# Cross-attention on one core: the order of the matmuls in the tail is changed

### Which function is being tuned?

```python
a = layer_norm(ctx_2048, gamma, beta)                  # (16, 361, 512)
Q, K, V = heads(x @ Wq.T), heads(a @ Wk.T), heads(a @ Wv.T)
scores = einsum('bhtd,bhsd->bhts', Q, K) * 32 ** -0.5  # masked with -inf where the mask is 0
attn = softmax(scores, axis=-1)
out = einsum('bhts,bhsd->bhtd', attn, V).reshape(16, 100, 512) @ Wo.T
return x + tanh(gate) * out
```

### What was edited?

In TensorE's program the first keys' product of batch 15 comes ahead of batch 13's sums, and the first product of values of batch 15 ahead of batch 14's sums. The last sums are a function of their own, issued one group ahead of the last values. The last output of the first three groups goes group by group through the four pieces. On ScalarE the values of chunk 1 are kept ahead of the split of the attention of batches 12 to 14.

```diff
-            def last_values(g):
-
+            def last_sums(g):
                 pe.wait_ge(probs_ready, G * LAST + g + 1)
                 if g == 0:
 
                     pe.wait_ge(attn_scaled, LAST)
+                elif g == 1:
+
+                    pe.wait_ge(v_kept, SC * LAST + 1)
                 for c in range(SC):
...
+
+            def last_values(g):
                 if g == 0:
 
                     pe.wait_ge(v_kept, SC * B)
...
-            def most_out(m):
-
-                if m == 0:
+            def most_out(g):
+
+                if g == 0:
                     pe.wait_ge(attn_lo, G * QN)
                     pe.wait_ge(s_kept, SC * G * B)
-                for g in range(G - 1):
-                    if m == 0:
-                        pe.wait_ge(last_lo, g + 1)
+                pe.wait_ge(last_lo, g + 1)
+                for m in range(DC):
                     split_product(piece_banks[m][:, 0:QCOLS], woh[:, g, out_columns(m)], wol[:, g, out_columns(m)],
                                   attnTh[:, g], attnTl[:, g], g == 0, False)
...
             scores(b, 1)
+            k_projection(LAST, 0)
             probability_sums(b - 1)
-            k_projection(LAST, 0)
             scores(b, 2)
...
             for g in range(G):
                 values(b, g)
+            v_projection(LAST, 0)
             near_sums()
-            v_projection(LAST, 0)
             v_projection(LAST, 1)
             v_projection(LAST, 2)
+
+            last_sums(0)
             for g in range(G):
+                if g < G - 1:
+                    last_sums(g + 1)
                 last_values(g)
-            for m in range(DC):
-                most_out(m)
+            for g in range(G - 1):
+                most_out(g)
             for m in range(DC):
                 rest_out(m)
...
             keep_v(LAST, 0)
+            keep_v(LAST, 1)
             for g in range(G):
                 split_attn_hi(QN - 1, g)
-            keep_v(LAST, 1)
             keep_v(LAST, 2)
```

### What does the profiler show before the change?

The page is one execution under the profiler, slowest core; times in us unless marked ns, Lnnn a source line. Parts: engine busy times, 40 slices in busy tenths (PEclk is TensorE's granted clock), DMA queues, the critical chain, the costliest instruction groups (busy, mean ns, idle before and its releaser), DMA issues.

```text
span 465.1 us, 13013 instructions
## 1 busy us (share of the span) xinstructions
PE 458.1 (98%) x5487; PEld 396.6 (85%) x5487; DVE 374.3 (80%) x646; ACT 333.7 (72%) x573; POOL 116.8 (25%) x71
## 2 busy tenths in 40 slices
PE   9999999899999999999999999999999999999997
PEld 9989978688888888888888888888888888889876
DVE  6387979797998799897869787877978597889872
ACT  4463659979788879787968779787576586759650
POOL 0000015042424222232323141212323231425600
PEclk9999999999999999999999999999999999999999
DMA  8987441432223230605142321212122123101101
GB/s 242 316 253 251 128 129 49 145 87 79 91 70 116 76 111 8 197 3 160 42 137 67 120 84 52 89 52 89 35 67 71 42 69 126 53 20 42 38 1 72
DMA packets 31906, 45.12 MB, mean 97 GB/s; under 512 B 5768, under 2 KB 24024, under 8 KB 31848
## 3 DMA queue, kind: packets, MB, share of 16 engines
q1 hardware_dynamic: 31848, 44.29, 30.5%
HBM read 40.24 MB, written 4.02 MB: 95 GB/s over the span
## 4 chain that ended last, share of the span: by engine, by line
PE 87%; DVE 8%; ACT 2%; issue 1%; POOL 1%; DVEq 0%; POOLq 0%; ACTq 0%
PE ps_w L374 21%; PE ps_w L375 19%; PE ps_w L376 19%; PE ps_s L519 10%; PE ps_av L539 6%; PE ps_av L552 2%; DVE probs L1160 2%; DVE maxima L1151 1%; DVE maxima L1155 1%; PE ps_s L374 1%; PE ps_s L375 1%; PE ps_s L376 1%; PE ps_s L380 1%; DVE q_sb L1160 1%; PE ps_s L416 1%
## 5 line engine op out<-in xcount | busy, mean ns | idle before, releaser
L973 POOL PARTITION_ALL_REDUCE maxima<-maxima x64 | 115.7, 1808 | 303.9 <-DVE maxima L1155 303.9
L765 ACT ACTIVATE probs<-ps_s,key_all 128x400 f32<-128x400 f32 x180 | 110.1, 681 | 38.5 <-PE ps_s L519 38.4
L1160 DVE TENSOR_TENSOR probs<-probs,maxima 128x1200 f32<-128x1200 f32 x60 | 83.5, 1392 | 2.3 <-POOL maxima L973 2.3
L772 ACT ACTIVATE probs<-probs 128x1200 f32<-128x1200 f32 x60 | 72.3, 1205 | 16.8 <-DVE probs L1160 16.5
L519 PEld LDWEIGHTS ps_s<-q_sb,kT 32*128 32x128 f32 (+1 forms) x1536 | 46.1, 179 | 15.0 <-issue 14.3
L519 PE MATMUL ps_s<-q_sb,kT 32*128 32x100 f32 (+1 forms) x1536 | 56.9, 277 | 0.0
L1151 DVE TENSOR_TENSOR maxima<-probs 128x400 f32<-128x400 f32 x60 | 35.3, 588 | 24.3 <-ACT probs L765 23.9
L756 ACT ACTIVATE v_all<-ps_w,key_all 128x512 f32<-128x512 f32 (+1 forms) x47 | 31.9, 680 | 25.6 <-PE ps_w L376 25.6
L374 PE MATMUL ps_w<-wqh,wkh 128*128 128x362 f32 x128 | 43.6, 341 | 0.0
L376 PE MATMUL ps_w<-wqh,wkl 128*128 128x362 f32 x128 | 42.3, 331 | 0.0
L375 PE MATMUL ps_w<-wql,wkh 128*128 128x362 f32 x128 | 41.7, 325 | 0.0
(11 more groups left out here) (176 smaller groups left out, 947.7 us busy)
## 6 DMA issues: line engine op xcount, KB each, us to landing
cT<-in_ctxT SPq DMA_DIRECT2D x32, 361.0 KB, 3.3
ctx_sb<-in_ctx SPq DMA_DIRECT2D x16, 512.0 KB, 3.9
ctx_sb<-in_ctx SPq DMA_DIRECT2D x16, 210.0 KB, 4.4
std_bc<-std_scratch SPq DMA_DIRECT2D x16, 180.5 KB, 3.3
recip_bc<-recip_scratch SPq DMA_DIRECT2D x56, 50.0 KB, 1.9
v_all<-in_xT SPq DMA_DIRECT2D x3, 800.0 KB, 7.3
x_all<-in_xT SPq DMA_DIRECT2D x12, 200.0 KB, 3.3
out_columns_dram<-x_all SPq DMA_DIRECT2D x12, 200.0 KB, 2.6
```

The source lines that it names most:

```text
L765: nc.scalar.activation(probs_of(b)[:, g, c].rearrange("p (j t) -> p j t", j=HG), ps_s[:, :, c * T:(c + 1) * T], ACT.Identity, bias=key_all ...
L772: nc.scalar.activation(probs_of(b)[:, g], probs_of(b)[:, g], ACT.Exp, scale=scale).then_inc(probs_ready, 1)
L973: nc.gpsimd.partition_all_reduce(rowmax[:, g % 2], colmax[:, g % 2], P, bass.bass_isa.ReduceOp.max).then_inc(rowmax_ready, 1)
L1160: nc.vector.tensor_tensor(probs_of(b)[:, g], probs_of(b)[:, g], rowmax[:, g % 2:g % 2 + 1].to_broadcast([P, SC, GT]), ALU.subtract).then_i ...
```

### What were the times without the change?

| what | before |
|---|---|
| median of 3 runs | 467.0 us |
| profiled execution: time, span | 466.89 us, 465.1 us |
| TensorE matmuls (PE) busy | 458.1 us, 98% |
| VectorE (DVE) busy | 374.3 us, 80% |
| ScalarE (ACT) busy | 333.7 us, 72% |
| GpSimd (POOL) busy | 116.8 us, 25% |
| chain that ended last, by engine | PE 87%, DVE 8%, ACT 2% |
| mean granted TensorE clock | 0.999 of full speed |

### Did it help?

| | before | after |
|---|---|---|
| median of 11 runs | 467.0 us | 465.55 us |
| lowest to highest | 466.19 to 467.96 us | 464.08 to 466.28 us |
| profiled execution: time, span | 466.89 us, 465.1 us | 465.09 us, 463.3 us |
| chain that ended last: PE, DVE | 87%, 8% | 95%, 3% |

The account below looks back on a forecast made before the run. TensorE was taken to bound the kernel, busy 98% of the span. Closed stops less one cost, 0.62 + 0.29 + 0.27 - 0.15 = 1.0 us, led to a forecast of 465.9 us, range 465.2 to 466.6.

Parts of the forecast that it names:

- Close TensorE's stops, no work leaves: Whole kernel: the change is worth the few TensorE stops it closes, with no arithmetic removed; together 1.0 us.
- The wait for batch 13's sums: Batch 13's sums wait for VectorE's last added chunk; a keys' product now runs in that time, gaining 0.62 us.
- A product of values ahead of batch 14's sums: Between batch 14's values and sums: one more change between small and wide matmuls, estimated to cost 0.15 us.
- Filling the wait for the last kept values: Before the values of group 0: the sums of group 1 fill the wait for the last kept values, gaining 0.29 us.
- Output by groups: At the output product's restart: four pieces to work through before the next group is needed, gaining 0.27 us.
- VectorE's delay: Batch 13's inversion, ahead of VectorE's next shifts: sums end some 1.5 us later, some 0.4 us remains as delay.
- the strongest way to a slower kernel: VectorE's chain: the whole 1.5 us reaches the last values, only 0.27 us returns at the output; 468.2 us; slower 0.08.

### Why was the prediction right on the time and wrong in its sum?

The main cause of the gain is that TensorE, the engine that sets the end, hardly stops any more in the tail, the stretch from the scores of batch 14, group 1, to the last matmul. The tail takes 46.42 instead of 48.16 us, 1.74 us less (by one trace of each kernel), and the median went from 467.0 to 465.55 us (ratio 0.9963). Of the 1.74 us, 0.60 us are won by the start of the last values, 0.76 us from there to the first output matmul, and 0.38 us in the output. The first part needs three edits together: with the keys' product put back behind batch 13's sums, or the product of values behind batch 14's sums, or ScalarE's old order, each alone, the last values start 0.78, 0.64 or 0.58 us later. The rest belongs to the last section (last sums a group ahead, last output by groups): a kernel with the rest of the change without it gained 0.58 us on the tail, the last section 1.16 us on top.

- **"Close TensorE's stops, no work leaves": held.** The forecast was 1.0 us in its sum and 465.9 us as the time, in a range of 465.2 to 466.6 (467.0 us less the sum is 466.0). Direction and range held; the sum was too small by 0.7 us, through the terms that follow.
- **The wait for batch 13's sums, put at 0.62 us: mis-sized, and not worth anything by itself.** Start against start it gives 0.84 us. The idle time beside a row begins at the end that the profile gives for the matmul before it: each of these matmuls is recorded with 0.25 us, but where nothing waits the next one starts 0.02 us behind its start, so some 0.2 us of the stop lie inside the recorded matmul. (The Trainium skill, "Perfetto Trace Analysis", section "Tensor Engine Instruction (MATMUL, LD_WEIGHTS)", says that a matmul's end is an estimate from its size and a delay for SBUF; the two numbers here, 0.62 and 0.84 us, fit that.) And the step alone on the kernel before took only 0.17 us off the tail (466.47 us, ratio 0.9997), most of it through a shorter stop further on, while in the changed kernel putting it back costs 0.68 us. A lead of TensorE counts only as far as the next thing it has to wait for.
- **"A product of values ahead of batch 14's sums costs 0.15 us": wrong in sign, the step that failed.** It took that move for a mere change of shapes. With the keys' product first, TensorE reaches batch 14's sums 0.86 us earlier, but they need a PSUM bank that VectorE frees at 436.6 to 436.7 us in either case; without the move TensorE waits there 0.88 us. With only this move put back the changed kernel's tail is 0.48 us longer. The change of shapes does cost something: the 36 wide matmuls of batch 15's values took 8.66 instead of 8.43 us. But the sums themselves, no longer right behind other small matmuls, took 2.22 instead of 2.48 us, which makes up for it. The prediction named no rows for its 0.15 us.
- **Filling the wait for the last kept values, put at 0.29 us: the mechanism held, the size did not.** When the values of group 0 start, the changed kernel has the sums of group 1 behind it, 0.5 us of work that the kernel without the last section still has to do after a wait of 0.41 us. Together with a stop inside the small matmuls that was shorter (0.21 instead of 0.45 us from one start to the next), that stretch gained 0.76 us. ScalarE's new order is part of it: with the old one the values wait 0.46 us, and the tail is 0.27 us longer. In the changed kernel the last chunk is kept at 447.72 us and the values start at 447.77 us, so by these rows a still longer lead of TensorE would be lost there.
- **Output by groups, put at 0.27 us: held, mis-sized.** From the first output matmul to the last it takes 8.65 us, against 9.05 us without the last section, 0.40 us less. The 0.27 us leave out the restart: the matmul behind the stop is followed after 0.29 us where the others are after 0.18 us.
- **VectorE's delay, put at 0.4 us: it was 0.08 us.** The prediction had sums 1.5 us later and 0.48 us of idle time, which leaves 1.0 us; it gives no row for the 0.4 us. The inversion came 1.1 us later, but the subtraction behind it took 1.34 instead of 1.80 us, as GpSimd's reduction (until 418.83 us) was all but over when it began at 418.81 us, and the idle time took up the rest: the scores that VectorE had waited for came earlier with TensorE. So the strongest way to a slower kernel, a delay that runs through VectorE to the end, had nothing to run with. The chain of waits that the prediction named for it was not VectorE's alone: from 415.74 to 419.19 us it ran through batch 13's sums, the keys' product and the scores on TensorE, the stretch that the change makes shorter.

That the range held is in part luck, through errors on opposite sides: a first term that is worth far less alone, and a cost that was a gain.

### What carries over to other kernels?

Before adding up stops of the engine that sets the end, go down its program with the lead that the first one gives, and ask at each later semaphore whether the other side comes earlier too; work that needs none of these (here a product of values) belongs in front of the first one that does not. Read the worth of a stop from starts of neighbouring instructions, in the stalled and in an unstalled place, and not from the idle time beside the row. And where two changes each close a stop on one path, try the pair: one alone may show nothing.

### What did the runs show of the hardware?

**A reduction on GpSimd and an operation of VectorE slow each other, and in these rows the one that starts later pays most.** Timeline of the kernel before, VectorE and then GpSimd (POOL):

```profile
410.62 0.57 DVE L1171 TENSOR_TENSOR prob_sums<-prob_sums,probs 128x400 f32<-128x400 f32 x1
...
414.58 1.11 DVE L1171 TENSOR_TENSOR prob_sums<-prob_sums,probs 128x400 f32<-128x400 f32 x1
...
417.69 1.80 DVE L1160 TENSOR_TENSOR q_sb<-q_sb,maxima 128x1200 f32<-128x1200 f32 x1
...
421.65 1.40 DVE L1160 TENSOR_TENSOR q_sb<-q_sb,maxima 128x1200 f32<-128x1200 f32 x1
```

```profile
414.36 1.52 POOL L973 PARTITION_ALL_REDUCE maxima<-maxima  x1 [7.61 <-DVE maxima L1155]
417.38 1.47 POOL L973 PARTITION_ALL_REDUCE maxima<-maxima  x1 [1.51 <-DVE maxima L1155]
422.03 2.35 POOL L973 PARTITION_ALL_REDUCE maxima<-maxima  x1 [3.18 <-DVE maxima L1155]
```

The same addition takes 0.57 us without and 1.11 us behind a reduction that began 0.22 us earlier; this 0.54 us would be most of the 0.62 us for which batch 13's sums waited (no run took the reduction away). The subtraction takes 1.80 us behind a reduction and 1.40 us ahead of one, and the reduction then takes 2.35 instead of 1.5 us. The Trainium skill, "SBUF — State Buffer", section "Who interferes with whom", says that a VectorE instruction with two SBUF inputs contends with a GpSimd instruction that reads SBUF, and that issue order decides who blocks; the order agrees here. The Trainium skill, "SBUF — State Buffer", section "Summary: rules for kernel authors", says that the second one to issue blocks until the first is done. Here the addition had ended at 415.69 us, ahead of the reduction's recorded end at 415.88 us, so by these rows (GpSimd's spans are rough) it was held for only part of it.

**A stop inside long rows of small matmuls sits at one place of the program; the fetch of instructions may be its cause.** Batch 14's 96 sums took 439.12 - 436.64 = 2.48 us in the kernel before, right behind 96 matmuls of values, 438.95 - 436.74 = 2.21 us behind a wait of 0.88 us (keys' product first, alone), and 440.94 - 438.72 = 2.22 us without a wait, behind a wide product (the changed kernel). In the last sums and values six of the eight kernels stop, for 0.14 to 0.45 us from one matmul's start to the next where 0.02 us is usual, and all six at the same place, ahead of the 58th or 59th matmul from the end; the profile calls it "issue" (0.20 us at 451.37 in the kernel without the last section). A wait ahead does not take it away by itself: that kernel waited 0.41 us at 447.51.

The profile counts 43 transfers of 16 KB on a queue that it calls "instruction", one for some 128 of the 5487 matmuls. Each of these stops, that in batch 14's sums included, ends 1.2 to 1.5 us after such a transfer landed; the two kernels without a stop in the last values come to that place 1.45 and 1.8 us after the landing. That fits a TensorE that has run out of instructions, though 1.45 us lies within the range of those that stop; no run tested it. For a sum of stops it means that a lead or a delay ahead of such a row need not come out of it at its own length: the wait of 0.46 us that ScalarE's old order gave the changed kernel cost 0.27 us.
